# A reordered linear attention stage, a refinement bias in bf16 parts, and smaller moves, in a two-layer transformer kernel

### What is the reference?

```python
# second block: channel mix (x is normalised)
x_prev = concat([zeros, x[:, :-1]])
r = sigmoid((mu_r*x + (1-mu_r)*x_prev) @ W_r.T)
k = square(relu((mu_k*x + (1-mu_k)*x_prev) @ W_k.T))
x = x + r * (k @ W_v.T)

# third block, first half: per chunk of 128 rows, 16 heads of 8
inter  = einsum('bhvk,bhck->bhcv', M, qc)
scores = einsum('bhcd,bhed->bhce', qc, kc) * tril
intra  = einsum('bhce,bhev->bhcv', scores, vc)
M      = M + einsum('bhcv,bhck->bhvk', vc, kc)
x = x + (inter + intra) @ wo

# fourth block: two iterations of shared and routed experts, then
refined = gelu(integrated @ refine_w1 + refine_b1) @ refine_w2 + refine_b2
out = xf + integration_weight * refined
```

### Which lines change?

In the linear attention stage the order of each engine's iteration is new. TensorE turns the result of `t - 1` first, then makes the chunks' sums, and projects `t + 1` only after the fourth chunk; the channel mix's turn uses bank 3 in place of bank 0. VectorE mixes after the third chunk, and adds the channel mix last. ScalarE copies the turned tiles first, and makes the gates ahead of `x1`. POOL normalises for the channel mix ahead of `hn`. The statistics' last copy is left out where the tile index is a constant.

In the refinement the bias enters through bf16 ones and three bf16 parts of the bias, in rows 0, 32 and 64 of one 65-row operand, in place of float32 ones and a one-row float32 operand; POOL makes the parts before the dense levels. The last updates go between the results of the first half, and TensorE's order in the second half is written out. In the expert iterations some evacuations of turned tiles go from VectorE to ScalarE, four scalings become one broadcast product, and some updates stand elsewhere in their step.

```diff
+def with_b_done(t):
+    return min(t + AHEAD + 1, NSEQ)
...
-    if not turned_in(g) or any(f <= g < f + 3 for f in LATE_STARTS):
+    if not turned_in(g) or any(f <= g < f + 3 for f in LATE_STARTS) or GROUPS[g - 5][0] == "S" or GROUPS[g][2] == 2:
         return ()
     return (GROUPS[g][2] - 1,)
...
-for _ph, _at in ((0, 16), (1, 30), (2, 45)):
+for _ph, _at in ((0, 16), (1, 30), (2, 44)):
...
         # POOL, linear attention
                 kvs(t, t % 2)
...
+                if s is not None and s + 1 < NSEQ:
+                    b_norm(s + 1)
                 if t + 2 < NSEQ:
                     hn(t + 2, t % 2)
                 if s is not None:
                     b_square(s)
-                    if s + 1 < NSEQ:
-                        b_norm(s + 1)
...
         # POOL, ahead of the dense levels
             pool.memset(ones, 1.0).then_inc(S["p_set"], 1)
+            pool.memset(parts, 0.0).then_inc(S["b_split"], 1)
+            for n in range(3):
+                row = slice(32 * n, 32 * n + 1)
+                left = wl("fb2row")[row]
+                for m in range(n + 1):
+                    pool.tensor_copy(parts[row], left).then_inc(S["b_split"], 1)
+                    if m < n:
+                        pool.tensor_tensor(left, left, parts[row], ALU.subtract).then_inc(S["b_split"], 1)
...
         # VectorE, statistics
                 for j in range(TILES):
-                    last = dve.bn_aggr(mvt[:, k, j], stat[:, k, j])
-                last.then_inc(done_tiles, 1)
-                dve.wait_ge(done_tiles, total)
-                dve.tensor_copy(tiles(MV[:, n], t), mvt[:, k]).then_inc(S["st_c"], 1)
+                    last = dve.bn_aggr(mvt[:, k, j] if looped else MV[:, n, t * TILES + j], stat[:, k, j])
+                if looped:
+                    last.then_inc(S["st_b"], 1)
+                    dve.wait_ge(S["st_b"], t + 1)
+                    last = dve.tensor_copy(tiles(MV[:, n], t), mvt[:, k])
+                last.then_inc(S["st_c"], 1)
...
         # VectorE, linear attention
-                if t + 1 < NSEQ:
-                    mask_m(t + 1, 1 - k)
                 chunk(t, k, 0)
-                if t + 2 < NSEQ:
-                    scales(t + 2)
                 chunk(t, k, 1)
-                if s is not None:
-                    b_mix(s)
+                if t > 0:
+                    residual(t - 1, 1 - k)
                 chunk(t, k, 2)
+                if s is not None:
+                    b_mix(s)
                 chunk(t, k, 3)
+                if t + 2 < NSEQ:
+                    scales(t + 2)
+                if t > 0:
+                    residual_stats(t - 1, 1 - k)
+                if t + 1 < NSEQ:
+                    mask_m(t + 1, 1 - k)
                 across(t, k)
-                if t > 0:
-                    residual(t - 1, 1 - k)
                 if s is not None:
                     b_add(s)
-                if t > 0:
-                    residual_stats(t - 1, 1 - k)
-                if s is not None:
                     b_stats(s)
                     variances(s)
...
         # VectorE, refinement
-            for f in range(HSEQ):
-                refined(f)
-            for m in range(HT):
+            refined(0)
+            refined(1)
+            for f in (2, 3):
+                for m in range(TILES * (f - 2), TILES * (f - 1)):
+                    update(3, m)
+                refined(f)
+            for m in range(2 * TILES, HT):
                 update(3, m)
             for f in range(HSEQ, NSEQ):
                 refined(f)
...
         # ScalarE, linear attention
+                if t > 0:
+                    turned(t - 1, 1 - k)
+                if t + 1 < NSEQ:
+                    project_turned(t + 1, 1 - k)
+                if s is not None:
+                    b_copies(s)
+                if t > 0 and t + 2 < NSEQ:
+                    b_root(t + 2)
                 if t + 1 < NSEQ:
                     project(t + 1, 1 - k)
-                if t > 0 and t + 2 < NSEQ:
-                    b_root(t + 2)
                 if s is not None:
-                    b_copies(s)
+                    b_gates(s)
                 if t + 2 < NSEQ:
                     x1(t + 2)
-                if s is not None:
-                    b_gates(s)
-                if t > 0:
-                    turned(t - 1, 1 - k)
...
         # TensorE, linear attention
+                if t > 0:
+                    finish_turn(t - 1, 1 - k)
+                inside(t, k, 0)
                 if t + 1 < NSEQ:
-                    project(t + 1, 1 - k)
-                earlier(t, k)
-                inside(t, k, 0)
+                    project_turn(t + 1, 1 - k)
                 if s is not None:
                     b_turn(s)
                 inside(t, k, 1)
+                if t > 0:
+                    finish(t - 1, 1 - k)
                 inside(t, k, 2)
                 inside(t, k, 3)
+                if t + 1 < NSEQ:
+                    project(t + 1, 1 - k)
+                earlier(t, k, s)
                 if s is not None:
                     b_products(s)
-                if t > 0:
-                    finish(t - 1, 1 - k, min(t + 2, NSEQ))
-                if s is not None:
                     b_values(s)
...
         # TensorE, refinement
-                pe.matmul(PS[:, 4 + f % 4, :].rearrange("p (j d) -> p j d", j=TILES), ones[0:1],
-                          wl("fb2row")[0:1].unsqueeze(1).to_broadcast([1, TILES, P]), start=True, stop=False)
+                pe.matmul(PS[:, 4 + f % 4, :].rearrange("p (j d) -> p j d", j=TILES), ones[0:65],
+                          parts[0:65].unsqueeze(1).to_broadcast([65, TILES, P]), start=True, stop=False)
...
-            for a in (0, HSEQ):
-                for f in range(a, a + HSEQ + 2):
-                    if f < a + HSEQ:
-                        f_turn(f)
-                    if a < f <= a + HSEQ:
-                        f_first(f - 1)
-                    if f >= a + 2:
-                        f_second(f - 2)
+            for f in range(HSEQ + 2):
+                if f < HSEQ:
+                    f_turn(f)
+                if 0 < f <= HSEQ:
+                    f_first(f - 1)
+                if f >= 2:
+                    f_second(f - 2)
+            f_turn(4)
+            f_first(4)
+            f_turn(5)
+            f_first(5)
+            f_second(4)
+            f_turn(6)
+            f_first(6)
+            f_turn(7)
+            f_second(5)
+            f_first(7)
+            f_second(6)
+            f_second(7)
```

More of the change, by code:

```diff
@@ L75 @@
 p_t p_h p_q a_x a_g a_t a_l v_b v_ab v_c v_el v_up
-f_t f_x f_1 f_g f_2 e_t e_x v_x
+f_t f_x f_1 f_g f_2 e_t e_x b_split v_x
 """.split()
@@ L173 @@
 SORT_N = 16
+B_PARTS = 10
 UPDATES = {}
-for _ph, _at in ((0, 16), (1, 30), (2, 45)):
+for _ph, _at in ((0, 16), (1, 30), (2, 44)):
     for _m in range(HT):
-        UPDATES.setdefault(_at + (_m // 2 if _ph == 2 else UPDATE_STEPS[_m]), []).append((_ph, _m))
+        UPDATES.setdefault(_at + ((_m + 1) // 2 if _ph == 2 else UPDATE_STEPS[_m]), []).append((_ph, _m))
 def slot_tiles(g):
@@ L623, in _ @@
                 if t == NSEQ - 3:
+                    pool.wait_ge(S["b_ot"], NSEQ)
                     pool.tensor_copy(CWr[:, 0], flat).then_inc(S["w_split"], 1)
@@ L708, in _ @@
             pool.memset(ones, 1.0).then_inc(S["p_set"], 1)
+            pool.memset(parts, 0.0).then_inc(S["b_split"], 1)
+            done = 1
+            for n in range(3):
+                row = slice(32 * n, 32 * n + 1)
+                left = wl("fb2row")[row]
+                for m in range(n + 1):
+                    pool.wait_ge(S["b_split"], done)
+                    pool.tensor_copy(parts[row], left).then_inc(S["b_split"], 1)
+                    done += 1
+                    if m < n:
+                        pool.wait_ge(S["b_split"], done)
+                        pool.tensor_tensor(left, left, parts[row], ALU.subtract).then_inc(S["b_split"], 1)
+                        done += 1
+            assert done == B_PARTS
+            pool.wait_ge(S["b_split"], B_PARTS)
             pool.wait_ge(S["z_fill"], 16 * Z_FILLS)
@@ L763, in _, with all_stats @@
         def _(dve):
-            def all_stats(t, k, src, n, done, total=None):
-                total = done + t + 1 if total is None else total
-                read, done_tiles = S[f"st_a{done // NSEQ}"], S["st_b"]
+            def all_stats(t, k, src, n, done, looped=False):
+                read = S[f"st_a{done // NSEQ}"]
                 for j in range(TILES):
@@ L889, in b_stats @@
                 dve.wait_ge(S["b_x"], s + 1)
-                all_stats(s, 1 - s % 2, X, 0, 2 * NSEQ, STATS_B[s])
+                all_stats(s, 1 - s % 2, X, 0, 2 * NSEQ)
             def variances(s):
@@ L973, in _ @@
                 k, s = t % 2, with_b(t)
+                chunk(t, k, 0)
+                chunk(t, k, 1)
+                if t > 0:
+                    residual(t - 1, 1 - k)
```

(86 more changed lines are left out.)

14 lines of the change are left out of this document (8 added, 6 removed).

### Where does the old version spend its time?

How to read it: one execution, slowest core, us unless ns; L and a number is a source line. 1 busy time by engine, 2 the same in 40 slices (tenths; PEclk the granted TensorE clock), 3 DMA queues, 4 the chain that set the end, 5 groups by cost and what they waited for, 6 DMA issues and landing times.

```text
span 1112.0 us, 13381 instructions
## 1 busy us (share of the span) xinstructions
PE 803.6 (72%) x3976; PEld 557.9 (50%) x3976; DVE 685.9 (62%) x1653; ACT 584.6 (53%) x1034; POOL 491.5 (44%) x426
## 2 busy tenths in 40 slices
PE   7799995778887698879954575634765668665478
PEld 4588884444444466758743454423433344443244
DVE  6632336388878776474805686756754778667543
ACT  5654445444542365685622377634754767665522
POOL 1411112346547624054375254356735663576620
PEclk9999998799999799999976688767987989888788
DMA  9920000000000000000015134635555545431123
GB/s 352 425 28 1 0 1 1 0 1 1 1 1 0 1 1 1 1 1 1 12 53 170 30 110 168 175 103 179 201 181 158 168 133 168 138 114 60 38 64 105
DMA packets 75923, 92.92 MB, mean 84 GB/s; under 512 B 24032, under 2 KB 61920, under 8 KB 73808
## 3 DMA queue, kind: packets, MB, share of 16 engines
q1 hardware_dynamic: 65248, 65.87, 18.5%
q0 software_dynamic: 10464, 25.66, 7.2%
q10 hardware_dynamic: 144, 0.59, 0.2%
HBM read 45.95 MB, written 46.13 MB: 83 GB/s over the span
## 4 chain that ended last, share of the span: by engine, by line
PE 36%; DVE 22%; ACT 19%; issue 11%; another core or an unknown queue 9%; DMA 2%; POOL 1%; SPq 0%; DVEq 0%; ACTq 0%; POOLq 0%
PE PS L1831 3%; PE PS L1719 3%; PE PS L1690 3%; DVE TEMP_R L1110 3%; PE PS L1799 2%; PE PS L1913 2%; ACT KEEP L1565 2%; PE PS L1680 2%; ACT KEEP L1496 2%; ACT TEMP_R L1495 2%; ACT L1539 2%; PE PS L1930 2%; PE PS L1627 2%; PE PS L2111 2%
## 5 line engine op out<-in xcount | busy, mean ns | idle before, releaser
L737 POOL DMA_INDIRECT KEEP<-moved,small x96 | 104.5, 1088 | 110.3 <-issue 52.6
L2059 PE MATMUL PS<-KEEP,TEMP 128*64 128x128 f32 x480 | 44.3, 331 | 115.7 <-issue 53.3
L2039 PE MATMUL PS<-TEMP,KEEP 128*128 x320 | 114.4, 497 | 18.6 <-ACT TEMP L1552 13.5
L659 POOL DMA_INDIRECT slots<-KEEP,small x96 | 99.5, 1037 | 53.2 <-issue 28.0
L1552 ACT ACTIVATE TEMP<-PS 128x512 f32<-128x512 f32 (+2 forms) x92 | 51.7, 562 | 115.0 <-DVE TEMP L1176 67.0
L2059 PEld LDWEIGHTS PS<-KEEP,TEMP 128*64 128x64 f32 x480 | 33.1, 167 | 136.6 <-issue 62.2
L1176 DVE COPY TEMP<-PS 128x256 f32<-128x256 f32 (+1 forms) x92 | 43.8, 476 | 76.5 <-remote 48.1
L1913 PE MATMUL PS<-TEMP_R 128*128 128x512 f32 x288 | 78.8, 423 | 15.7 <-POOL TEMP_R L699 9.8
L2039 PEld LDWEIGHTS PS<-TEMP,KEEP 128*128 128x128 f32 x320 | 65.0, 219 | 47.0 <-issue 33.9
L605 POOL TENSOR_TENSOR KEEP<-KEEP 128x1024 f32<-128x1024 f32 x32 | 63.7, 2006 | 50.8 <-PE PS L1831 49.0
L1565 ACT ACTIVATE KEEP<-PS,TEMP 64x128 f32<-64x128 f32 x160 | 57.8, 361 | 45.5 <-remote 37.3
(11 more groups left out here) (269 smaller groups left out, 1980.1 us busy)
## 6 DMA issues: line engine op xcount, KB each, us to landing
slots<-LX SPq DMA_DIRECT2D x14, 1024.0 KB, 25.4
moved<-LX SPq DMA_DIRECT2D x20, 512.0 KB
TEMP<-slots SPq DMA_DIRECT2D x20, 512.0 KB
TEMP<-experts SPq DMA_DIRECT2D x80, 64.5 KB
TEMP<-seconds SPq DMA_DIRECT2D x1, 3072.0 KB, 10.1
TEMP<-early SPq DMA_DIRECT2D x1, 2765.0 KB, 12.0
TEMP<-experts SPq DMA_DIRECT2D x80, 32.5 KB
TEMP<-slots SPq DMA_DIRECT2D x10, 258.0 KB
```

What stands on the lines that cost most here:

```text
L659: pool.indirect_dma_start(dst, bass.IndirectOffsetOnAxis(ap=pos[:, h, 2 * m + k:2 * m + k + 1], axis=0), src, None).then_inc(SC[h], 16)
L737: pool.indirect_dma_start(G[:, n % 4, k, 0:w], None, src, bass.IndirectOffsetOnAxis(ap=pos[:, h, 2 * m + k:2 * m + k + 1], axis=0))\
L2039: last = pe.matmul(o, hT[:, e % 3, P * j:P * (j + 1)], EW2[:, 384 * (j % 2):][:, bass.ds(at[j], n)], start=True, stop=True)
L2059: last = pe.matmul(PS[side:side + EHID, bank, part], W1[:, e % 4, j, 1 + EHID * a:1 + EHID * (a + 1)], xTs[:, x % 2, a, part], start=a == ...
```

### How long did it take before?

| what | value |
|---|---|
| median of 3 runs | 1114.35 us (1114.21 to 1117.89) |
| the profiled execution: time, span of its trace | 1113.76 us, 1112.0 us |
| busy TensorE, VectorE, ScalarE, POOL | 803.6, 685.9, 584.6, 491.5 us |
| chain of waits, by engine | PE 36%, DVE 22%, ACT 19%, issue 11% |
| linear attention loop with its head and tail | about 205 to 381 us of the span |
| expert iterations | about 700 to 1052 us |
| refinement and output | about 1052 to 1112 us |

### Faster or slower?

The kernel now needs 0.69% more time.

The changed kernel is slower. Its ratio to the kernel before is 1.0069 (95% interval 1.0043 to 1.0095). The medians of 24 runs each are 1128.24 us (1112.81 to 1136.35) and 1113.58 us (1110.43 to 1119.62). The ratio is smaller than the quotient of these medians, 1.0132, because it leaves out the nine of the changed kernel's runs that lie more than 1.5% above its fastest. The profiled execution took 1120.61 us, with a span of 1118.8 us.

What follows compares the result with a forecast made beforehand. It took a chain through PE, DVE and ACT to set the linear attention loop's period, neither TensorE nor VectorE being full. The terms, 1114.35 - 4 - 11 - 1 - 1, gave about 1097 us, range 1087 to 1107 us.

Steps and rivals of the forecast that it cites:

- these five iterations gain nothing: Linear attention loop, iterations with channel mix: the new order's chain adds up to 23.2 us against 23.04, so no gain.
- about 16 us in place of 18.75: Linear attention loop, three iterations without channel mix: the same chain sums to about 16 us each, down from 18.75.
- 4 us gained by the loop's end: Last iterations and tail of the linear attention loop: about 4 us go.
- The side that was named as the strongest way to be slower: `x1`, `hn` add 2.69 us to five loop iterations, reloads keep refinement's second half's start: about 1122 us; slower: chance 0.03.
- The refinement: Last stage: cheaper bf16 bias products (6 to 7 us) and updates moved between the first half's results, together 11 us gained.
- The head: Before the first projection: the dropped copies of statistics give about 1 us.
- The expert iterations: Evacuations moved to ScalarE and moved updates: sign unknown, put at 1 us gained.

### Why was the prediction wrong?

**Main cause.** The new order of the linear attention loop made that loop 15.35 us longer (191.23 us in place of 175.88), which more than cancels what the refinement gained (14.72 us). The head came 3.57 us earlier and the expert iterations took 9.36 longer, and with these the span grew by 6.8 us. POOL takes the channel mix's square behind `hn`, which needs ScalarE's `x1`, which now stands behind the gates. TensorE therefore stands still for 4.33 us in each of the five iterations that hold both blocks, and restarts at half its clock. With the square put ahead of `hn` and nothing else altered, the loop took 173.3 us and the kernel 1101.07 us, a ratio to the kernel before of 0.9891 in place of 1.0069. With the whole loop's order of before and the rest of the change kept, it was 0.9878. The loop is not the only place where undoing something helps: with the loop left as changed and all updates of the expert iterations put back where they were, the ratio was 0.9895. With the square and the updates both put back it was 0.9834, so the two gains add up only in part, and what the updates cost stays open (below).

**The step that failed: "these five iterations gain nothing", with a sum of 23.2 us for each.** The chain was named rightly, with 1.65 us of `x1` and 1.04 us of `hn` in it, but its links were given the durations of the trace before. There the iteration's longest pause of TensorE was 1.41 us, at a clock of 1.00, and POOL was idle beside the four-number statistics that follow the add. Neither held after the change. An iteration measured 25.2 to 26.0 us. After the pause the granted clock was 0.50 for 4.47 us: eight products took 2.07 us in place of 1.06, and the first chunk's sums 2.92 in place of 1.88. In every other iteration one of these statistics took longer, 1.97 us in place of 0.17 for example, beside a POOL product. With five spare products in the pause, whose result nobody uses, the clock stayed at 1.00, an iteration took 24.4 us, still 1.2 above the sum, and the loop 182.3. So 8.9 of the 15.35 us hang on the clock and on what it displaced. Which links of the 23.2 us were short beyond these cannot be said, as its terms are not listed. The Trainium skill says in "TensorE: Matmul & The Clock Gate", section "What's actually happening", that "the default state is throttled, and activity releases the throttle"; the trace agrees, with 0.50 behind 4.33 us of standing still, and 1.00 behind the pauses that were left with the square put ahead (1.81 us) and with the spare products (1.11 us).

**The same step, for the iterations without the channel mix: "about 16 us in place of 18.75", 4 us gained by the loop's end.** From the last channel mix's values to the last product with `lwo` the kernel before takes 54.5 us (375.66 less 321.20) and the changed one 61.7 (387.44 less 325.76). In the first of these iterations three statistics took 6.08 us beside POOL's instructions, and POOL made `hn`, which had waited for `x1`, ahead of the next sequence's outer products, so that TensorE waited too. From the first chunk's sums of one iteration to those of the next (in the last one, to its products with `lwo`) the three took 26.0, 17.2 and 15.8 us, so only the last two come near the 16. Nor would 4 us have been gained without the pauses of 4.33 us: with the square put ahead of `hn` the same stretch took 56.1 us (369.23 less 313.14), still 1.6 more than before, and its three iterations 19.7, 17.2 and 15.8.

**The side that was named as the strongest way to be slower** was that the two instructions add their 2.69 us in full to each of the five iterations, together with a refinement that keeps its tail, at about 1122 us. The first half came in another form: the period of these iterations grew by 2.2 to 3.0 us, of which the restart is a part. The second half did not come. Its chance, 0.03 for slower by over 0.5%, was far too small for a loop whose sum had come out equal to the old one with no reserve.

**The refinement: right, and undersized.** 11 us were forecast, 14.7 measured (58.3 to 43.6 us). The bias product fell from 1.12 to 0.38 us, against a guess of 0.3. The idle 4.20 us ahead of the second half went. The parts of this change were not tried apart. In all six other variants of the changed kernel the stage took 42.4 to 43.3 us.

**The head: right, and undersized.** The first projection came 3.6 us earlier (1.9 to 3.8 in the seven kernels with the change), against about 1 us for the dropped copy of the statistics. That the copy alone did it was not tried.

**The expert iterations: not settled.** They were put at 1 us gained with the remark that the sign was unknown; the one trace shows 9.4 us lost. VectorE then waits about 9 us for gathered rows at the first update of each of three phases, where it waited 1 us or less before. With the updates behind the elements these waits shrink to under 2 us, yet the stage took 427.6 us. From the table load of the 15th softmax to that of the last, the four kernels with updates ahead of the elements take 237.0 to 248.8 us and the four without, the kernel before among them, 229.7 to 235.1, which supports a cost of some microseconds. Ahead of that, three kernels with the same instructions took 174.3, 187.0 and 191.3 us, so a cost of this size cannot be told from how much the stage differs from kernel to kernel, and what causes that stays open. With all updates put back the kernel's ratio fell from 1.0069 to 0.9895; with the square put ahead in both kernels, it fell from 0.9891 to 0.9834, where the intervals overlap. The evacuations that moved to ScalarE and the joined scalings were not tried by themselves.

### What carries over to other kernels?

When a loop is reordered, the chain that closes it has to be added up again with every engine's queue in its order, for an instruction that merely stands ahead of the needed one (here `hn` ahead of the square) joins the chain with all that it waits for. A sum that comes out equal to the old period is a warning and not a draw: a new long pause of TensorE (4.33 us here, and not the 1.81 and 1.11 us of two variants) is paid for again in the work behind it, and an instruction that was short beside an idle neighbour need not be short where it lands. Where one stage's length differs by 20 us between kernels that run the same instructions in it, gains are read stage by stage from the traces, since the total hides them, and a gain in that stage needs more than one trace.

### What did the runs show of the hardware that was not expected?

- Useless products on TensorE made the kernel faster: 3.39 us of them in each of five iterations lowered the ratio from 1.0069 to 0.9972.
- VectorE instructions on 4 numbers in a partition took 1.90 to 2.23 us beside POOL's products and cast, in place of 0.17; in the kernel before, one such instruction in each iteration already took 1.55 us. An add of 128x512 with both inputs in SBUF took 2.01 us with the square put ahead and 2.38 us with the spare products, in place of 1.07. VectorE's products that read a bank kept their 1.22 us beside the same POOL products.
- The same program of the expert iterations took 412.2 and 431.7 us in two kernels that differ only in a swap of two POOL instructions in the linear attention loop; they ran on two chips, on which the kernel before took the same time.
